# GRU with turn 0 from a stored product of guess and reset gate, its side work moved, and one tile of routed rows fewer

### What is the reference?

```python
# layer 0: shared expert + top-2 of 8 routed experts, h_r = 256
x = x + (shared_out + routed_out) / 3
# layer 1: a GRU over 2048 steps of 2 sequences, 512 wide
def step(h, xs):
    xzt, xrt, xht = xs
    z = sigmoid(xzt + h @ U_z + vz)
    r = sigmoid(xrt + h @ U_r + vr)
    hh = tanh(xht + r * h @ U + vh)
    h_new = (1.0 - z) * h + z * hh
    return (h_new, h_new)
x = x + scan(step, 0, xs)
```

### Which lines change?

The input stage also computes, for each tile, the reset gate from the shares alone and its product with the guess, and stores it. Turn 0 of a chunk loads that product and has no reset sum; RESETS loses turns 0 and 2 and gains turn 1. Side work moves: adding x from turn 0 to turn 1, turning the output rows from the end of turn 1 to the end of turn 2 and keeping them from turn 1 to turn 4, the change from turn 2 to turn 3, and the squares from turns 6, 0 and 4 (end) to turns 0, 1 and 4 (ahead of the candidate). In turn 4 the low part of the update gate of stream 1 goes ahead of its reset sum. The routed rows have 71 tiles; the cleared memory stays at 72.

```diff
-SLOTS = B * T * TOP_K // ROWS + E
+
+
+SLOTS = B * T * TOP_K // ROWS + E - 1
...
-RESETS = (0, 2, 3, 4, 5)
+RESETS = (1, 3, 4, 5)
...
+CLEARED = -(-SLOTS // ROWS_CLEARED) * ROWS_CLEARED
...
+                    sp.wait_ge(rh_guessed, i + 1)
+                    for q in range(PER_TILE):
+                        sp.dma_start(g.guess_rh[i, q], rh0[:, :, q, :]).then_inc(guess_stored, 16)
...
+                                act.wait_ge(guess_stored, 2 * 16 * PER_TILE * i)
+                            nc.scalar.activation(rh0, by_time(shares[:, :, R]), ACT.Sigmoid).then_inc(reset_done, 1)
                             nc.scalar.activation(z0, by_time(shares[:, :, Z]), ACT.Sigmoid).then_inc(gates_done, 1)
...
+                    dve.wait_ge(reset_done, i + 1)
+                    dve.wait_ge(guessed, i + 1)
+                    nc.vector.tensor_tensor(rh0, rh0, guess[:, :, 0:TILE].rearrange("p k (q t) -> p k q t", t=CH),
+                                            ALU.mult).then_inc(rh_guessed, 1)
...
+                        if i >= 1 and n == 1:
+                            dve.wait_ge(reset_done, i)
...
+                    sp.dma_start(guess_rh[b][:], guesses_rh[b * CHUNKS]).then_inc(guess_loaded[b], 16)
...
-                        if ahead == 0 and not followed and k == 0:
-                            if gate == R:
+                        if not followed and k == 0 and (ahead == 0 or gate == R):
+                            if gate == Z:
                                 pe.wait_ge(share_loaded[b], 16)
                         else:
                             pe.wait_ge((r_done, z_done, cand_done)[gate][b], resets(c, k) if gate == R else n + ahead)
-                            if gate == R and k + ahead == TURNS:
+                            if gate == Z and k + ahead == TURNS:
...
-                            if k <= EXACT:
-                                pe.wait_ge(rh_done[b], c * (EXACT + 1) + k + 1)
+                            if k == 0:
+                                pe.wait_ge(guess_loaded[b], 2 * 16 * (c + 1))
+                            elif k <= EXACT:
+                                pe.wait_ge(rh_done[b], c * EXACT + k)
                             else:
                                 pe.wait_ge(rh_step_done[b], c * FINE + k - EXACT)
-                            step = rh16[b][:] if k <= EXACT else rh_step(b, k)
+                            step = guess_rh[b][:] if k == 0 else rh16[b][:] if k <= EXACT else rh_step(b, k)
...
-                        for gate, b in ((R, 0), (Z, 0), (R, 1), (C, 0), (Z, 1)):
+                        for gate, b in ((Z, 0), (C, 0), (Z, 1)):
...
+                        if k == EXACT + 1:
+                            low(1, Z, n)
                         total(1, R, r_sum)
                         if k < EXACT:
                             seed(1, C, 0)
                         if k == EXACT + 1:
                             low(1, C, n)
-                            low(1, Z, n)
...
-                    if k == 1 and followed:
+                    if k == 2 and followed:
...
+                    if k == EXACT + 1 and followed:
+                        square_steps(c - 1, EXACT + 3)
...
                     if k == 0 and followed:
+                        square_steps(c - 1, EXACT + 1)
+                    if k == 1 and followed:
                         square_steps(c - 1, EXACT + 2)
-                    if k == 1 and followed:
+                    if k == EXACT + 1 and followed:
                         keep_y(c)
-                    if k == EXACT + 1 and followed:
-                        square_steps(c - 1, EXACT + 3)
                     if k == EXACT + 2 and followed:
                         square_change(c)
-                    if k == TURNS - 1:
-                        square_steps(c, EXACT + 1)
 
                 all_chunks(act, turn)
-                square_steps(CHUNKS - 1, EXACT + 2)
                 keep_y(CHUNKS)
-                square_steps(CHUNKS - 1, EXACT + 3)
+                for k in range(1, FINE + 1):
+                    square_steps(CHUNKS - 1, EXACT + k)
                 square_change(CHUNKS)
...
-                        if k == 0:
-                            nc.vector.tensor_tensor(rh16[b][:], r16[b][:], guess[b][:], ALU.mult).then_inc(rh_done[b], 1)
-                        elif k <= EXACT:
+                        if k <= EXACT:
...
-                    if k == 0 and followed:
+                    if k == 1 and followed:
                         add_x(c)
-                    if k == EXACT - 1 and followed:
+                    if k == EXACT and followed:
                         changed(c)
...
-    g.x_sorted, g.routed = [dram(n, [SLOTS * ROWS, D]) for n in ("x_sorted", "routed_rows")]
+    g.x_sorted, g.routed = dram("x_sorted", [CLEARED * ROWS, D]), dram("routed_rows", [SLOTS * ROWS, D])
```

More of the change, by code:

```diff
@@ L385, in _ @@
                 sp.wait_ge(made_empty, 1)
-                sp.dma_start(all_rows, nothing.to_broadcast([P, SLOTS // ROWS_CLEARED, ROWS_CLEARED * D])
+                sp.dma_start(all_rows, nothing.to_broadcast([P, CLEARED // ROWS_CLEARED, ROWS_CLEARED * D])
                              ).then_inc(cleared, 16)
@@ L779, in _ @@
                 for q in range(RING):
-                    pool.wait_ge(stored[q], 16 * (SLOTS // RING))
+                    pool.wait_ge(stored[q], 16 * len(range(q, SLOTS, RING)))
                 pool.wait_ge(h_turned, SLOTS)
@@ L969, in input_shares @@
         shares = sb("shares", [P, PER_TILE, 3, KD, CH])
-        z0 = x_cols[:, HELD - 1, 0:2].bitcast(F16).rearrange("p s q -> p (s q)").rearrange(
-            "p (k q t) -> p k q t", k=KD, q=PER_TILE)
+        z0, rh0 = [x_cols[:, HELD - 1, 2 * n:2 * n + 2].bitcast(F16).rearrange("p s q -> p (s q)").rearrange(
+            "p (k q t) -> p k q t", k=KD, q=PER_TILE) for n in range(2)]
         keep0, gain0, guess = [sb(n, [P, KD, TILE + 2], F16) for n in ("keep0", "gain0", "guess")]
@@ L986, in input_shares @@
         stored = sem("stored")
-        gates_done = sem("gates_done")
+        gates_done, reset_done, rh_guessed = sem("gates_done"), sem("reset_done"), sem("rh_guessed")
         cleared, gain_done, begun, guessed = sem("cleared"), sem("gain_done"), sem("begun"), sem("guessed")
@@ L1022, in _ @@
                 sp.wait_ge(stored, 3 * 16 * (TILES + 1))
-                sp.wait_ge(guess_stored, 16 * PER_TILE * TILES)
+                sp.wait_ge(guess_stored, 2 * 16 * PER_TILE * TILES)
                 sp.wait_ge(base_loaded, 16 * (TILES - 1))
@@ L1176, in guess_states @@
                     if i >= 1:
-                        dve.wait_ge(guess_stored, 16 * PER_TILE * i)
+                        dve.wait_ge(guess_stored, 2 * 16 * PER_TILE * i)
                     flat = lambda t: t[:].rearrange("p k t -> p (k t)")
@@ L1230, in gru @@
         long = [P, KD, ROW]
-        share_in, guess, x_add = sb("share_in", [P, 3, KD, CH]), sb("guess_in", flat, F16), sb("x_add", flat)
+        share_in, x_add = sb("share_in", [P, 3, KD, CH]), sb("x_add", flat)
+        guess, guess_rh = sb("guess_in", flat, F16), sb("guess_rh_in", flat, F16)
         keep, gain = sb("keep", long), sb("gain", long)
@@ L1260, in gru @@
         shares, guesses = g.shares.rearrange("i q p c k t -> (i q) p c k t"), g.guess.rearrange("i q p k t -> (i q) p k t")
+        guesses_rh = g.guess_rh.rearrange("i q p k t -> (i q) p k t")
         streams = range(B)
@@ L1299, in _ @@
                         sp.dma_start(guess[b][:], guesses[b * CHUNKS + after_c]).then_inc(guess_loaded[b], 16)
+                        sp.dma_start(guess_rh[b][:], guesses_rh[b * CHUNKS + after_c]).then_inc(guess_loaded[b], 16)
                     for b in streams:
@@ L1308, in _ @@
                     sp.wait_ge(share_loaded[b], 16 * (CHUNKS + 1))
-                    sp.wait_ge(guess_loaded[b], 16 * (CHUNKS + 1))
+                    sp.wait_ge(guess_loaded[b], 2 * 16 * (CHUNKS + 1))
             @block.tensor
@@ L1349, in total @@
                         if gate == C:
-                            if k <= EXACT:
-                                pe.wait_ge(rh_done[b], c * (EXACT + 1) + k + 1)
+                            if k == 0:
+                                pe.wait_ge(guess_loaded[b], 2 * 16 * (c + 1))
+                            elif k <= EXACT:
+                                pe.wait_ge(rh_done[b], c * EXACT + k)
                             else:
                                 pe.wait_ge(rh_step_done[b], c * FINE + k - EXACT)
-                            step = rh16[b][:] if k <= EXACT else rh_step(b, k)
+                            step = guess_rh[b][:] if k == 0 else rh16[b][:] if k <= EXACT else rh_step(b, k)
                         elif k == 0:
-                            pe.wait_ge(guess_loaded[b], 16 * (c + 1))
+                            pe.wait_ge(guess_loaded[b], 2 * 16 * (c + 1))
                             step = guess[b][:]
@@ L1488, in fine_rh @@
                     def fine_rh(b):
```

(3 more changed lines are left out.)

### What does the profiler show before the change?

How to read it: one execution, slowest core, us unless ns; L and a number is a source line. 1 busy time by engine, 2 the same in 40 slices (tenths; PEclk the granted TensorE clock), 3 DMA queues, 4 the chain that set the end, 5 groups by cost and what they waited for, 6 DMA issues and landing times. The chain is left out here.

```text
span 2098.6 us, 42840 instructions
## 1 busy us (share of the span) xinstructions
PE 1913.1 (91%) x17215; PEld 1634.9 (78%) x17215; DVE 1236.0 (59%) x2053; ACT 970.7 (46%) x1660; POOL 192.9 (9%) x244
## 2 busy tenths in 40 slices
PE   6899999999998999959989968888888888888887
PEld 5688888888877888828868848888888888888886
DVE  5562323323245555544555438888888888888887
ACT  5410111101134555522433336777777777777777
POOL 0037400000000111131312000000000000000000
PEclk9999999999999999979999979999999999999999
DMA  7587611001125444455756431111111111111111
GB/s 275 189 320 251 228 40 40 30 11 40 41 81 192 154 154 154 142 201 200 243 181 213 175 126 37 56 55 55 55 55 55 55 55 55 55 55 55 55 55 65
DMA packets 122663, 238.91 MB, mean 114 GB/s; under 512 B 26053, under 2 KB 59077, under 8 KB 116698
## 3 DMA queue, kind: packets, MB, share of 16 engines
q1 hardware_dynamic: 104026, 177.02, 24.6%
q0 software_dynamic: 18560, 60.83, 8.1%
HBM read 126.66 MB, written 111.15 MB: 113 GB/s over the span
## 5 line engine op out<-in xcount | busy, mean ns | idle before, releaser
L1317 PE MATMUL gate_b<-steps,u_hi 128*128 128x128 f16 x4096 | 255.0, 220 | 63.5 <-DVE steps L1624 59.3
L1317 PEld LDWEIGHTS gate_b<-steps,u_hi 128*128 128x128 f16 x4096 | 229.8, 98 | 87.9 <-DVE steps L1624 74.7
L1546 DVE TENSOR_TENSOR_SCAN h_b<-keep_b,gain_b 128x520 f32<-128x520 f32 (+1 forms) x224 | 278.2, 1242 | 15.4 <-DVE gain_b L1605 2.9
L619 DVE TENSOR_TENSOR work<-work,sh_factor 128x512 f32<-128x512 f32 x64 | 44.0, 688 | 348.1 <-PE sh_factor L415 328.2
L466 ACT ACTIVATE work<-sh_up 128x512 f32<-128x512 f32 x64 | 38.3, 599 | 446.5 <-PE sh_up L415 446.5
L1317 PE MATMUL gate_b<-h_b,u_hi 128*128 128x128 f16 x2560 | 164.0, 219 | 21.5 <-DVE h_b L1546 19.9
L1317 PEld LDWEIGHTS gate_b<-h_b,u_hi 128*128 128x128 f16 x2560 | 148.5, 97 | 35.7 <-DVE h_b L1546 31.3
L1476 ACT ACTIVATE cand_b<-gate_b 128x512 f32<-128x512 f32 (+1 forms) x224 | 133.9, 598 | 81.5 <-PE gate_b L1317 79.7
L1065 PE MATMUL in_bank<-in_x_lo,w_hi 128*128 128x512 f32 x384 | 153.5, 400 | 0.0
L1317 PE MATMUL gate_b<-rh_b,u_hi 128*128 128x128 f16 x2048 | 136.0, 220 | 1.1
L1317 PEld LDWEIGHTS gate_b<-rh_b,u_hi 128*128 128x128 f16 x2048 | 116.6, 98 | 15.7 <-issue 7.9
(11 more groups left out here) (248 smaller groups left out, 4397.4 us busy)
## 6 DMA issues: line engine op xcount, KB each, us to landing
share_in_b<-input_shares SPq DMA_DIRECT2D x34, 768.0 KB, 4.8
input_shares<-in_shares SPq DMA_DIRECT2D x24, 1024.0 KB, 4.0
x_sorted<-work SPq DMA_DIRECT2D x1, 18432.0 KB, 48.0
x_cols<-x_sorted SPq DMA_DIRECT2D x72, 256.0 KB, 2.6
routed_rows<-x_cols POOLq DMA_DIRECT2D x72, 256.0 KB, 2.4
work<-in_x_dram SPq DMA_DIRECT2D x8, 1024.0 KB, 5.8
work<-in_x_dram POOLq DMA_DIRECT2D x32, 256.0 KB, 3.1
shared_t<-x_cols SPq DMA_DIRECT2D x8, 1024.0 KB, 5.1
```

What stands on the lines that cost most here:

```text
L1317: ins = nc.tensor.matmul(to[:, m, :], weights[:, k, m * P:(m + 1) * P], columns[:, k, :], start=False, stop=m == KD - 1 and k == KD - 1, s ...
L1546: return nc.vector.tensor_tensor_scan(flat(to), flat(keep), flat(gain), 0.0, ALU.mult, ALU.add)
```

### How fast was the old version?

| | us |
|---|---|
| median of 3 runs (lowest, highest) | 2100.35 (2098.59, 2102.38) |
| the profiled execution, its span | 2100.28, 2098.6 |
| PE busy in the span | 1913.1 (91%) |
| DVE busy | 1236.0 (59%) |
| ACT busy | 970.7 (46%) |
| routed stage, 635 to 890: PE busy | 252.2 of 255 |
| input stage, 950 to 1240: PE, DVE, ACT busy | 270.2, 145.7, 100.1 of 290 |
| GRU, 1240 to 2090: PE, DVE, ACT busy | 753.3, 689.6, 606.6 of 850 |
| granted TensorE clock in the GRU | 0.99 |

### What did the forecast say?

The prediction took the GRU's recurrence (sums, activation, gain, scan, step) to end the waits. Terms -3 -2 +4 +6.5 +3 -3.5 gave +5 us, less a little: 2104 us, range 2088 to 2114.

### What happened to the run time?

The edit saved 0.63% of the run time.

The changed kernel takes 2087.85 us (median of 4 runs, 2086.83 to 2088.73) against 2101.36 us of the kernel before, run beside it: a ratio of 0.9937 (95% interval 0.992 to 0.9954), 13.5 us faster. The profiled execution has a span of 2085.1 us against 2098.6.

What follows compares the result with a forecast made beforehand.

Steps and rivals of the forecast that it cites:

- One tile of routed rows fewer gives 3.5 us: Routed rows: 71 turns in 245.6 us are 3.46 us each, so one fewer saves 3.5 us.
- Turn 0 hands over some 2 us sooner: GRU, turn 0: one reset sum less per stream and chunk saves 1.9 us, and PE loses two seeds as well.
- Most of it is given back before the chunk ends, 0.2 us is left: GRU: moved side work delays later turns, leaving 0.2 us per chunk: -3 us, and -2 us for chunk 0.
- The change ahead of turn 3's gain: GRU, turn 3: the change, 1.29 us, moves from turn 2, where it fitted, to ahead of a gain.
- adding x ahead of turn 1's gain: GRU, turn 1: adding x, about 1.3 us, now sits ahead of the gain.
- ScalarE's seeds in the shorter turn 2: GRU, turn 2: ScalarE's seeds delay the candidate; no separate size given.
- The square ahead of turn 4's candidate lets it come sooner only by the lead left at its reset gate: GRU, turn 4: a 1.92 us square fills ScalarE's 2.08 us idle, limiting the candidate's advance to that at its reset gate.
- The extra pass costs 0.9 us in seven tiles, 6.5 us: Input stage: ScalarE's extra 1.90 us pass ahead of the split exceeds 0.9 us slack, stalling PE in seven tiles, +6.5 us.
- 3 us at the hand-over, 4 us at the tail: Product, stores and loads between input stage and GRU add about 3 us; three squares after the last chunk add 4 us.
- If each chunk keeps the whole lead, about 2.4 us, the kernel takes 2073 us: GRU, strongest opposite case: side work finds gaps, 16 chunks give 38 us; chance of faster overall 0.28.
- the step on the GRU: GRU before the tail: -3 us from 0.2 us per chunk, and -2 us for chunk 0.

### Why was the prediction wrong?

The forecast was 2104 us, 2088 to 2114, slower likelier than faster; the kernel took 2087.85 us, 13.5 us less than before. The main cause of the gain is that turn 0 of a chunk no longer computes its reset gate and has no reset sum, as the product of guess and reset gate is loaded. A chunk takes 50.51 us in place of 52.25 (medians of one execution each), and the GRU 29.7 us less. With the product loaded and every piece of side work at its old place the kernel took 2087.15 us, a chunk 50.63 us, and the GRU 27.1 us less. With the moves and no product, and the row store out of the way of the loads, it took 2103.64 us against 2101.09. Both runs with the product also renew the reset gate in turn 1 in place of turn 2, and what this alone is worth was not tried: with the side work at its old place, 1.11 us of a chunk's 1.61 are there when turn 1 starts, and 0.50 come within turns 1 and 2.

- **"One tile of routed rows fewer gives 3.5 us."** The size fits: the input stage began 3.86 us sooner. It was not tried alone, and single executions differ by 2 to 3 us at this point.
- **"Turn 0 hands over some 2 us sooner."** Right: turn 1 starts 1.89 us sooner.
- **"Most of it is given back before the chunk ends, 0.2 us is left."** This is the step that failed; it alone put the time on the wrong side. Of 1.89 us, 1.73 are left at the chunk's end. By the traces, in us from the start of the last scan of turn 6 (medians from the third chunk on; "product alone" is the kernel with all side work at its old place):

| event | before | changed | sooner by | product alone | sooner by |
|---|---|---|---|---|---|
| turn 1 starts | 6.28 | 4.39 | 1.89 | 5.17 | 1.11 |
| turn 3 starts | 19.34 | 17.30 | 2.04 | 17.73 | 1.61 |
| turn 4 starts | 26.89 | 25.39 | 1.50 | 25.28 | 1.61 |
| turn 4's first candidate | 33.28 | 31.56 | 1.72 | 31.67 | 1.61 |
| turn 5 starts | 36.75 | 35.01 | 1.74 | 35.14 | 1.61 |
| next last scan | 52.24 | 50.51 | 1.73 | 50.63 | 1.61 |

  The change ahead of turn 3's gain does give back about half a microsecond, as was said. But adding x ahead of turn 1's gain, and ScalarE's seeds in the shorter turn 2, which were to give back more, leave the lead of the changed kernel at turn 3 no smaller than at turn 1. Part of this is that turning the rows (1.04 us) now fills PE's wait ahead of turn 3. First the kernel before, then the changed one:

```profile
1637.02 3.03 PE L1317 MATMUL gate_b<-h_b,u_hi 128*128 128x128 f16 x48 [1.24 <-DVE h_b L1546]
```

```profile
1632.07 1.04 PE L1345 MATMUL y_turned_b<-ident,y_b 128*128 128x128 f32 x8
...
1633.37 3.03 PE L1335 MATMUL gate_b<-h_b,u_hi 128*128 128x128 f16 x48 [0.26 <-DVE h_b L1567]
```

  And turn 4 gains 0.2 us, with the low part of its update gate now ahead of its reset sum. The moves with no product gain as much there (0.2 us), the product alone gains nothing there. In the whole kernel the new places are worth nothing (2087.85 against 2087.15 us): 2.6 us less in the GRU, 3.1 us more after it.
- **"The square ahead of turn 4's candidate lets it come sooner only by the lead left at its reset gate."** Close: the lead was 1.5 us at that gate and 1.7 us at the candidate. So the square did not hold the candidate at its old time; what the forecast had too small was the lead that reaches the gate. What the square costs is a further gain: with the square behind both candidates, and the row store out of the way of the loads, the kernel took 2078.74 us, 0.58 us less a chunk.
- **"The extra pass costs 0.9 us in seven tiles, 6.5 us."** Right mechanism, and nearly the size: with the pass behind the split the input stage took 308.2 us in place of 315.6, so 7.4 us, about 1.1 us in each of seven tiles (the kernel took 2081.73 us, 6.1 us less). But the stage grew by 12.0 us, and the other 4.6 us were left out of the sum. VectorE's product of 1.23 us was counted only at the stage's end, while in each tile it stands ahead of the making of x1 (layer 0's output), for which PE waits: some 3 us by the trace, not tried alone. Twelve more matmuls at the lower granted clock (0.50), 0.43 us apart in place of 0.23, are some 2 us.
- **"3 us at the hand-over, 4 us at the tail."** 4.4 and 3.7 us. What the 4.4 us are made of was not tried.
- **"If each chunk keeps the whole lead, about 2.4 us, the kernel takes 2073 us."** In the GRU this other side was much the nearer one: 1.73 us a chunk, 29.7 us in place of 38.

With the step on the GRU put right (-29.7 in place of -5 us) and the input stage at 12 us, the same sum gives -3.9 + 12.0 + 4.4 - 29.7 + 3.7 = -13.5 us.

### What carries over to other kernels?

When a sum is taken out of the first turn of a recurrence, the lead it gives is lost only where other work still stands on the chain at the new, earlier times. Walk such a chain with every event moved, the blocker too; a remainder of 0.2 us out of 2, left over from many small terms, is best taken as unknown (here 1.73 us were left). Before a piece of work that a DMA waits for is moved later, read what stands behind that DMA in its issuer's program: here it was the next chunk's loads. In a stage bound by TensorE, look for the slack ahead of each tile (0.9 us here) on every engine that feeds the split, not only on the one that gets the larger pass.

### What did the runs show that was not expected?

With the side work moved and no product, a row store moved from turn 2 to turn 4 cost 43 us without adding a byte: 2146.51 us, against 2103.64 us with the same moves and each store put one turn of SyncE's loop later. SyncE waited for the rows that the store takes, the loads of guess and shares behind it went out late, and PE stood 51.0 us for shares. The Trainium skill, page "DMA: Bandwidth & Descriptors", section "Anatomy of one DMA — SWDGE (gpsimd) path", says that a semaphore wait happens on the issuing sequencer before dispatch and that the DMA engines themselves wait on none. The trace, here of SyncE's queue, agrees: the share loads are issued at 1619.35, behind a store at 1614.64 that goes out only once ScalarE has kept the rows (its copy starts at 1613.83). The Trainium skill, page "Trainium Kernel Development and Optimization", section "Key Constraints", says that issuing from several engines only saves the issue time. No run here issued these loads from a second engine; the run that mended it kept the one queue and changed only the order of its waits.

The changed kernel stands close to that edge: its share loads go out at 1655.72 and the first seed that needs them runs at 1663.80, with 7.0 us to land. A row store 1.7 us later after turn 1's start (the square moved behind the candidates) was enough for PE to wait for shares in 25 places, 17.3 us in all, and for the kernel to lose more than its whole gain, 2105.5 us. The changed kernel can store so late because turn 0 lost its reset gate: that gate's seed needs the shares 43.4 us after the last scan of turn 6, the first seed of the changed kernel needs them at 47.7 us, and its loads go out at 39.7 us.

The time that a share load takes to land does not go by the number of small loads ahead of it. The rows between 1300 and 2060 us of the kernel before, of the moves with no product (two small loads), of the changed kernel (four), and of the changed kernel with the square behind and the store later (four) are, in this order:

```profile
share_in_b<-input_shares SPq DMA_DIRECT2D x30, 768.0 KB, 4.8
share_in_b<-input_shares SPq DMA_DIRECT2D x26, 768.0 KB, 7.3
share_in_b<-input_shares SPq DMA_DIRECT2D x29, 768.0 KB, 7.0
share_in_b<-input_shares SPq DMA_DIRECT2D x30, 768.0 KB, 4.8
```

Where it took 7.0 us or more, the two share loads were issued 0.52 us apart and 0.6 us behind the last small load; where it took 4.8 us, 1.03 us apart and at least 2.5 us behind. Which of the two distances it goes by was not tried.
